# Toeplitz blocks for both halves from one product, a row stage without GpSimd, one-hots for three tiles per instruction

### What does this kernel compute?

```python
def reference(...):
    h = _L0_tok_ref(x, W, b, cls_token, pos_embed)          # patches @ W.T + b, class row ahead, + pos
    h = concat([h, _L0_txt_ref(x_txt, emb0, emb1, emb2, proj1, proj2)], axis=1)
    h = h + _L0_attn_ref(layernorm(h), ...)
    return h + _L0_ffn_ref(layernorm(h), ...)

def _L0_txt_ref(ids, ...):   # three vocabulary ranges; the upper two are 64 wide and projected
    out += where(mask, table[local] (@ proj.T), 0);  return out * sqrt(256)

def _L0_attn_ref(x, ...):    # L = 64 positions, H = 256 channels
    k = _s4_kernel(...)      # r = einsum('abhn,hnm->abhm', v, 1 / (z - w)) * dt
                             # k_f = r00 - r01 * r10 / (1 + r11);  k = irfft(k_f * 2 / (1 + omega))
    out = irfft(rfft(x, 128) * rfft(k, 128))[..., :L]       # causal convolution by channel
    return silu(out + x * D)

def _L0_ffn_ref(x, ...):
    gate = softmax(x @ w_gate.T);  top 2 of 8 -> cw
    h = gelu(einsum('td,edh->teh', x, W1) + b1);  y = einsum('teh,ehd->ted', h, W2) + b2
    return einsum('ted,te->td', y, cw)
```

### Which lines change?

- Patch inputs use six buffers instead of two, gathers run six deep instead of three, and the loops are unrolled.
- The S4 product that GpSimd did moves to VectorE, where it uses the same code as two others.
- One matmul gives a Toeplitz block for all 128 partitions. The basis wraps around, and ScalarE's copy zeroes what the causal convolution must not see, by a 0/1 scale for each partition. The DMAs that copied the blocks are gone.
- Statistics of the patch tiles come ahead of the text loop. GpSimd computes the inverse deviation (and minus mean times it) in four steps; ScalarE normalizes the text tiles, VectorE the patch tiles.
- In the row stage ScalarE makes all high parts and VectorE all low parts, with three buffers in place of two.
- The one-hots of three tiles are built by three instructions of 128 x 768 on 16-bit data, in place of twelve of 128 x 128; TensorE reads them with a stride of six elements.

```diff
-xP_sb = [B[:, 1536 + 768 * s:1536 + 768 * (s + 1)] for s in range(2)]
+xP_sb = [A[:, ARENA - 768 * (s + 1):ARENA - 768 * s] for s in range(NXP)]
...
-basis_sb = sb("basis_sb", [P, 2 * L - 1])
+basis_sb = B[:, 3840:3840 + 4 * L - 1]
+keep_sb = basis_sb[:, 3 * L - 1:4 * L - 1]
...
+hot_lo = [A16[:, 2 * hg_at + HOT * s:2 * hg_at + HOT * (s + 1)].rearrange("p (n u) -> p n u", u=2 * BATCH) for s in range(HOTS)]
+hot_hi = [A16[:, 2 * hg_at + HOT * (HOTS + s):2 * hg_at + HOT * (HOTS + s + 1)].rearrange("p (n u) -> p n u", u=2 * BATCH)
+          for s in range(HOTS)]
+many = A16[:, 2 * hg_at + 2 * HOTS * HOT + 4096:2 * hg_at + 2 * HOTS * HOT + 4096 + HOT].rearrange("p (n u) -> p n u", u=2 * BATCH)
...
-    for s in range(2):
-        sp.dma_start(xP_sb[s], xP[s * P:(s + 1) * P, :]).then_inc(patch_loaded[s], 16)
-    with sp.Fori(1, PT // 2) as i:
-        for s in range(2):
-            sp.wait_ge(S["patch_done"], 2 * i + s - 1)
-            sp.dma_start(xP_sb[s], xP[bass.ds((2 * i + s) * P, P), :]).then_inc(patch_loaded[s], 16)
+    for j in range(PT):
+        if j >= NXP:
+            sp.wait_ge(S["patch_done"], j - NXP + 1)
+        sp.dma_start(xP_sb[j % NXP], xP[j * P:(j + 1) * P, :]).then_inc(patch_loaded[j % NXP], 16)
...
-    quarter = L * D // 4
-    sp.wait_ge(S["toep_ready"], L // 2)
-    for n in range(4):
-        o = OT + quarter * n
-        sp.dma_start(A[64:128, o:o + quarter], A[0:64, o:o + quarter]).then_inc(toep_copied[n], 16)
...
-    s = n % 3
-    if n >= 3:
-    pool.wait_ge(gathered[s], 16 * (n // 3))
-    pool.indirect_dma_start(H3[:, PT + n, :], None, table,
-                bass.IndirectOffsetOnAxis(ap=idx[:, n:n + 1], axis=0)).then_inc(gathered[s], 16)
-pool.wait_ge(S["ca_ready"], 1)
...
-g.add(tt(p4[0], p4[0], p4[1], ALU.add))
-g(tt(p4[2], p4[2], p4[3], ALU.subtract))
-def inv_std(k, st, w):
-    pool.wait_ge(S[f"var{w}_ready"], k + 1)
-    var = mv[st][:, :].rearrange("p (s r) -> p s r", r=2)[:, :, 1]
-    nc.gpsimd.tensor_tensor(veps[st][:, :], var, eps3[:, :], ALU.add).then_inc(S[f"veps{w}"], 1)
-    pool.wait_ge(S[f"veps{w}"], k + 1)
-    nc.gpsimd.tensor_tensor(rstd[st][:, :], veps[st][:, :], expo[:, :], ALU.pow)\
-    .then_inc(S[f"rstd{w}_ready"], 1)
-def masked(k, st, turned):
-    if turned is not None:
-    pool.wait_ge(S["eT_psum"], turned)
-    pool.sem_inc(S["pool_tick"], 1)
...
+    if n >= NGA:
+    pool.wait_ge(gathered[n % NGA], 16 * (n // NGA))
+    pool.indirect_dma_start(H3[:, PT + n, :], None, table, bass.IndirectOffsetOnAxis(ap=idx[:, n:n + 1], axis=0))\
+    .then_inc(gathered[n % NGA], 16)
+def inv_std(q):
+    tt = nc.gpsimd.tensor_tensor
+    c = slice(3 * q, 3 * q + 3)
+    mean, var = [mv2[:, 6 * q:6 * q + 6].rearrange("p (s r) -> p s r", r=2)[:, :, r] for r in range(2)]
+    g = Link(pool, S["inv_step"], 3 * q)
+    pool.wait_ge(S["var_ready"], q + 1)
+    g(tt(veps[:, c], var, eps3[:, :], ALU.add))
+    g(tt(std2[:, c], veps[:, c], expo[:, :], ALU.pow))
+    g(tt(veps[:, c], mean, std2[:, c], ALU.mult))
+    tt(nmr[:, c], veps[:, c], neg3[:, :], ALU.mult).then_inc(S["rstd_ready"], 1)
+def masked(k):
+    if k >= 2:
+    pool.wait_ge(S["eT_psum"], k - 1)
+    for n in range(3 * k, 3 * k + 3):
+    pool.wait_ge(gathered[n % NGA], 16 * (n // NGA) + 16)
+    pool.sem_inc(S["pool_tick"], 1)
+    rows_ = H3[:, PT + 3 * k:PT + 3 * k + 3, 0:64]
     for w in range(2):
-    last = nc.gpsimd.tensor_tensor(e3[st][:, :, w, :], rows_,
-                       m2[:, 1 + w, :].unsqueeze(2).broadcast_to((P, 3, 64)), ALU.mult)
+    last = nc.gpsimd.tensor_tensor(e3[k % 2][:, :, w, :], rows_,
+                       MK[:, 1 + w, 3 * k:3 * k + 3].unsqueeze(2).broadcast_to((P, 3, 64)), ALU.mult)
     last.then_inc(S["e_ready"], 1)
 pool.wait_ge(S["masks_ready"], 1)
-for s in range(3):
-    pool.wait_ge(gathered[s], 16 * TRIPLES)
-masked(0, 0, None)
-masked(1, 1, None)
-with pool.Fori(0, (TRIPLES - 3) // 2) as i:
-    for st in range(2):
-    masked(2 * i + st + 2, st, 2 * i + st + 1)
-    inv_std(2 * i + st, st, "t")
-    inv_std(i, 2, "p")
-masked(TRIPLES - 1, 0, TRIPLES - 2)
-inv_std(TRIPLES - 3, 0, "t")
-inv_std(TRIPLES - 2, 1, "t")
-inv_std(PT // 3 - 1, 2, "p")
-inv_std(TRIPLES - 1, 0, "t")
-for k in range(TRIPLES2):
-    pool.wait_ge(S["xhi_dve" if k % 2 else "xhi_ready"], k // 2 + 1)
-    nc.gpsimd.tensor_tensor(X16[:, 3 * k:3 * k + 3, 1, :], x64[k % 2].rearrange("p (s d) -> p s d", d=D),
-                X16[:, 3 * k:3 * k + 3, 0, :], ALU.subtract).then_inc(S["row_ready"], 1)
+for k in range(4):
+    masked(k)
+for q in range(PT // 3):
+    inv_std(q)
+for k in range(TRIPLES):
+    inv_std(PT // 3 + k)
+    if k + 4 < TRIPLES:
+    masked(k + 4)
...
-        nc.scalar.activation(Tz[0:64, :, 2 * n:2 * n + 2], PS[0:64, 512 * (6 + n % 2):512 * (7 + n % 2)]
-                             .rearrange("p (t h) -> p h t", t=2), ACT.Copy).then_inc(S["toep_ready"], 1)
+        for u in range(2):
+            tt = 2 * n + u
+            last = nc.scalar.activation(Tz[:, :, tt], bank(6 + n % 2, D, D * u), ACT.Copy, scale=keep_sb[:, tt:tt + 1])
+        last.then_inc(S["toep_ready"], 1)
...
+    def norm(q):
+        act.wait_ge(S["rstd_ready"], q + 1)
+        for j in range(3 * q, 3 * q + 3):
+            nc.scalar.activation(x_tile(j), h_tile(j), ACT.Identity, bias=nmr[:, j:j + 1], scale=std2[:, j:j + 1])\
+                .then_inc(S["xn_ready"], 1)
     for k in range(TRIPLES):
-        if 0 < k < TRIPLES - 1:
-            text_copy(k + 1)
+        if k + 2 < TRIPLES:
+            text_copy(k + 2)
         for n in toeplitz_share(k):
             toeplitz_copy(n)
+        if k >= 2:
+            norm(PT // 3 + k - 2)
+    norm(PT // 3 + TRIPLES - 2)
+    norm(PT // 3 + TRIPLES - 1)
...
     def gate_copy(k):
         act.wait_ge(S["xT_psum"], k + 1)
-        if k >= 2:
-            act.wait_ge(S["gate_done"], k - 1)
-        s = k % 2
+        if k >= 3:
+            act.wait_ge(S["gate_done"], k - 2)
+        s = k % 3
         nc.scalar.activation(xT_sb[s], PS16[:, 2048 * s:2048 * s + 1536], ACT.Copy).then_inc(S["xT_ready"], 1)
     def rows_high(k):
-        if k % 2:
-            return
         act.wait_ge(S["x64_ready"], k + 1)
-        nc.scalar.activation(X16[:, 3 * k:3 * k + 3, 0, :], x64[k % 2].rearrange("p (s d) -> p s d", d=D), ACT.Copy)\
+        nc.scalar.activation(X16[:, 3 * k:3 * k + 3, 0, :], x64[k % 3].rearrange("p (s d) -> p s d", d=D), ACT.Copy)\
...
-    dve.sem_inc(S["ca_ready"], 1)
-    for outr, outi, vr, vi in ((s00r, s00i, v00r, v00i), (s01r, s01i, v01r, v01i)):
+    for outr, outi, vr, vi in ((s00r, s00i, v00r, v00i), (s01r, s01i, v01r, v01i), (s10r, s10i, v10r, v10i)):
...
+    def triple_stats(q):
+        if q >= 3:
+            dve.wait_ge(S["var_ready"], q - 2)
+        for j in range(3 * q, 3 * q + 3):
+            v.bn_stats(stats[q % 3][:, 6 * (j % 3):6 * (j % 3) + 6], h_tile(j)).then_inc(S["ln_step"], 1)
+    def triple_aggr(q):
+        dve.wait_ge(S["ln_step"], 3 * q + 3)
         dve.sem_inc(S["dve_tick"], 1)
-        for s in range(3):
...
-        dve.sem_inc(S["dve_tick"], 1)
-        for s in range(3):
-            last = v.bn_aggr(mv[st][:, 2 * s:2 * s + 2], stats[st][:, 6 * s:6 * s + 6])
-        last.then_inc(S[var_ready], 1)
-    def norm3(k, st, count, rstd_ready, signal):
-        dve.wait_ge(S[rstd_ready], count + 1)
-        for s in range(3):
-            v.tensor_scalar(x_tile(3 * k + s), h_tile(3 * k + s), mv[st][:, 2 * s:2 * s + 1],
-                            rstd[st][:, s:s + 1], ALU.subtract, ALU.mult).then_inc(S[signal], 1)
-    def text3(i, st):
-        dve.wait_ge(S["text_done"], i + 1)
-        link = Link(dve, S["h_text"], 6 * i)
-        for s in range(3):
-            n = 3 * i + s
-            link.add(v.scalar_tensor_tensor(out=h_tile(PT + n), in0=h_tile(PT + n), scalar=mk[:, bass.ds(n, 1)],
-                                            in1=text_psum(st, s), op0=ALU.mult, op1=ALU.add))
-        link.sync()
-        stats3(PT // 3 + i, st, link, "vart_ready")
-    def text_norm(i, st):
-        norm3(PT // 3 + i, st, i, "rstdt_ready", "xn_ready")
-    def patch_stats(i):
-        dve.wait_ge(S["h_patch"], 3 * i + 3)
-        stats3(i, 2, Link(dve, S["lnp_step"], 3 * i), "varp_ready")
+        for j in range(3 * q, 3 * q + 3):
+            last = v.bn_aggr(mv2[:, 2 * j:2 * j + 2], stats[q % 3][:, 6 * (j % 3):6 * (j % 3) + 6])
+        last.then_inc(S["var_ready"], 1)
...
-    n3 = TT // 3
-    with dve.Fori(0, (n3 - 3) // 2) as i:
-        for st in range(2):
-            text3(2 * i + st, st)
-        patch_stats(i)
-        for st in range(2):
-            text_norm(2 * i + st, st)
-        norm3(i, 2, i, "rstdp_ready", "xn_ready")
-    text3(n3 - 3, 0)
-    text3(n3 - 2, 1)
-    patch_stats(PT // 3 - 1)
-    text_norm(n3 - 3, 0)
-    text_norm(n3 - 2, 1)
-    norm3(PT // 3 - 1, 2, PT // 3 - 1, "rstdp_ready", "xn_ready")
-    text3(n3 - 1, 0)
-    text_norm(n3 - 1, 0)
+    for q in range(PT // 3):
```

(165 more changed lines are left out.)

10 lines of the change are left out of this document (removed).

### Where does the old version spend its time?

One profiled execution on the slowest core, in us unless ns is written; L12 is line 12 of the kernel. 1 busy time (PEld: TensorE's weight loads), 2 busy tenths in 40 slices (PEclk: granted clock), 3 DMA queues, 4 the chain that ended last, 5 costly groups with the idle time before them and its releaser, 6 DMA issues.

```text
span 1091.6 us, 27590 instructions
## 1 busy us (share of the span) xinstructions
PE 909.3 (83%) x8357; PEld 776.8 (71%) x8358; DVE 704.3 (65%) x1913; ACT 353.7 (32%) x680; POOL 496.8 (46%) x390
## 2 busy tenths in 40 slices
PE   6887867935513189999999999999999999999995
PEld 4664537934502178888888888888888888888884
DVE  8916894699689956666565757565655555565642
ACT  1102434635610043434343434232333333232321
POOL 5773440015400126565655556554546454545543
PEclk9996997965655589999999999999999999999998
DMA  6660034063390036565655555434444443444442
GB/s 183 182 158 1 1 68 88 3 228 122 128 227 8 9 91 133 111 130 114 131 116 127 118 127 108 83 65 80 71 78 68 78 75 71 73 72 78 69 67 29
DMA packets 128656, 102.89 MB, mean 94 GB/s; under 512 B 84219, under 2 KB 116354, under 8 KB 128226
## 3 DMA queue, kind: packets, MB, share of 16 engines
q0 software_dynamic: 26448, 39.21, 20.8%
q1 hardware_dynamic: 78460, 47.49, 17.6%
q10 hardware_dynamic: 23704, 15.65, 5.0%
HBM read 48.86 MB, written 32.49 MB: 75 GB/s over the span
## 4 chain that ended last, share of the span: by engine, by line
PE 66%; DVE 18%; DMA 5%; issue 4%; POOL 4%; ACT 1%; DVEq 1%; SPq 0%; POOLq 0%; ACTq 0%
PE PS L1290 11%; PE PS L1291 10%; PE PS L1292 10%; PE PS L1306 10%; PE PS L1305 10%; PE PS L1307 10%; DMA arena<-in_table,idx 4%; PE PS L1224 3%; DVE arena L1018 2%; DVE arena L904 2%; DVE arena L1017 2%; DVE stats L798 1%; POOL arena L393 1%; DVE stats_all L870 1%; DVE arena L808 1%
## 5 line engine op out<-in xcount | busy, mean ns | idle before, releaser
L476 POOL DMA_INDIRECT out_rows<-arena,sid x128 | 237.0, 1852 | 292.4 <-DVE arena L1108 254.8
L632 ACT ACTIVATE arena<-PS,b_sb 128x256 f32<-128x256 f32 x512 | 215.0, 471 | 436.8 <-PE PS L1292 432.9
L1290 PE MATMUL PS<-arena 128*128 128x256 f16 x1024 | 280.5, 274 | 32.2 <-DMA arena<-arena 18.9
L1291 PE MATMUL PS<-arena 128*128 128x256 f16 x1024 | 280.3, 274 | 0.0
L1292 PE MATMUL PS<-arena 128*128 128x256 f16 x1024 | 280.2, 274 | 0.0
L1306 PE MATMUL PS<-arena 128*128 x1024 | 279.1, 273 | 0.0
L1307 PE MATMUL PS<-arena 128*128 x1024 | 279.1, 273 | 0.0
L1305 PE MATMUL PS<-arena 128*128 x1024 | 279.1, 273 | 0.0
L1100 DVE SCALAR_TENSOR_TENSOR arena<-PS,arena 128x512 f32<-128x512 f32 x64 | 44.3, 691 | 245.0 <-issue 234.2
L462 POOL DMA_INDIRECT arena<-rows,sid x128 | 137.7, 1076 | 126.8 <-DVEq L1056 85.0
L1087 DVE TENSOR_TENSOR arena<-arena 128x512 f16<-128x512 f32 x256 | 177.7, 694 | 8.8
(11 more groups left out here) (222 smaller groups left out, 982.8 us busy)
## 6 DMA issues: line engine op xcount, KB each, us to landing
ring_arena<-in_wts SPq DMA_DIRECT2D x28, 512.0 KB, 3.8
out_rows<-arena ACTq DMA_DIRECT2D x1, 7296.0 KB, 24.5
ring_arena<-in_xP SPq DMA_DIRECT2D x18, 384.0 KB, 3.8
arena<-arena SPq DMA_DIRECT2D x4, 1024.0 KB, 13.5
rows<-arena ACTq DMA_DIRECT2D x1, 3840.0 KB, 14.1
rows<-arena ACTq DMA_DIRECT2D x1, 2304.0 KB, 10.2
arena<-in_wts SPq DMA_DIRECT2D x4, 512.0 KB, 5.7
arena<-rows,sid POOLq DMA_INDIRECT x128, 2.8
```

What stands on the lines that cost most here:

```text
L476: pool.indirect_dma_start(out, bass.IndirectOffsetOnAxis(ap=sid[:, c:c + 1], axis=0), ys[k % 2][:, D * u:D * (u + 1)], None, compute_op=AL ...
L632: nc.scalar.activation(hg[q][:, 256 * c:256 * (c + 1)], bank(2 + q, 256, 256 * c), ACT.Gelu, bias=b1_sb[:, bass.ds(e * FCH + (2 * q + c), 1)],
L1290: t.matmul(dst, hi, xhi[s][:, 256 * c:256 * (c + 1)], start=c == 0, stop=False)
L1291: t.matmul(dst, hi, xlo[s][:, 256 * c:256 * (c + 1)], start=False, stop=False)
```

### How fast was the old version?

| | before |
|---|---|
| median of 3 runs | 1089.6 us (1089.44 to 1090.23) |
| profiled execution, its own time | 1093.42 us |
| its span | 1091.6 us |
| DVE, PE, ACT, POOL busy in 96 to 172 us (text loop, 76 us) | 62.5, 54.9, 26.1, 31.1 us |
| the same in 234 to 298 us (row stage, 64 us) | 51.2, 35.0, 36.4, 31.2 us |
| the same in 314 to 370 us (one-hots, 56 us) | 54.7, 15.6, 4.1, 0 us |
| the same in 384 to 1091 us (experts, 707 us) | 409.5, 678.5, 242.6, 369.0 us |
| granted TensorE clock in these four | 0.90, 0.55, 0.50, 0.99 |

### What did the forecast say?

TensorE was taken as the bound once the experts run, so only the first 384 us could move. Front 3, rows 3 and one-hots 11 sum to 17 us off 1089.6, giving 1072 us, range 1052 to 1088.

### Did it help?

New time over old: 0.9669, so faster.

The changed kernel takes 1054.0 us (median of 4 runs, 1052.8 to 1055.6) against 1089.9 us (4 runs) on the same chip: ratio 0.9669, 95% interval 0.9652 to 0.9686, 35.9 us less.

What follows compares the result with a forecast made beforehand.

Steps and rivals of the forecast that it cites:

- the front: Start up to the convolution: S4 result about 17 us earlier, slower text loop gives most back, about 3 us stay.
- the row stage: Rows ahead of the gates: VectorE needs 2.1 us a triple, ScalarE becomes the bound, gain 2 to 4 us.
- the one-hots with their set-up: One-hot building on VectorE: 44 us falls to 32 us, about 11 us faster with two set-up copies.
- the experts: Stage after the first 384 us: TensorE is the bound there and the change leaves it alone.
- two at a time: One-hots on VectorE: 16-bit operands pass at double rate, 32 us in all; taken at three in four.
- the price of one instruction: One-hots on VectorE: a two-source op of 768 takes 0.55 us at double rate, 0.95 us at fp32 rate.
- the S4 result near 78 us: Front: with GpSimd's product on VectorE, the S4 result is ready about 17 us earlier.
- the text loop's new ring: Text loop: masks wait behind an earlier triple's inverse deviation on GpSimd; a turn takes about 7.3 us, formerly 5.5.
- ScalarE's triple: Row stage: ScalarE, doing every high part, needs 1.44 + 0.84 us a triple with handovers and becomes the bound.
- The slower side: Whole kernel: one-hots at full rate (+11) and front ring of 8 us a turn (+3 net), about 1100 us; slower 0.09.

### Why the direction was right and the size wrong

The change was forecast to save 17 us, leaving 1072; it saved 35.9, leaving 1054.0. All three stages that were to gain gained, and each gained more than forecast. In the two traces the front gives 13.4 us (forecast 3), the row stage 10.2 (forecast 3), the one-hots with their set-up 16.4 (forecast 11), together 40.0 where 17 were forecast; the experts nothing, as forecast. The front thus accounts for 10.4 of the 23 us that the forecast missed, the row stage for 7.2 and the one-hots for 5.4. The traces are of executions 40.6 us apart, the medians 35.9, so each of the three gains can be a few us too large.

**Main cause 1, the one-hots (16.4 us).** Three two-source instructions of 768 elements on VectorE take the place of twelve narrow ones, in a layout where six neighbouring 16-bit values lie innermost in every operand. A batch takes 1.41 us instead of 2.3, nineteen times. The same three instructions with one value repeated innermost took 948 ns each instead of 553, and the kernel 20.1 us more; the stretch then took 49.6 us, longer than the 44.0 of the kernel before, so that fewer and wider instructions alone gained nothing. That the 16-bit data would pass two at a time was the forecast, at three in four. The Trainium skill, "VectorE: DVE Perf Modes", section "What auto-detection actually checks", asks for every tensor to be 16-bit with step 1 or -1; by that rule the repeated value must lose the rate, and these two runs agree (553 and 948 ns). The term that was mis-sized is the price of one instruction: 0.55 us was the right duration, but they follow each other every 0.47 us, which over 57 of them is 4.6 us of the 5.4 missed; the stretch took 26.8 instead of 32 us.

**Main cause 2, the S4 product off GpSimd (13.4 us in the front).** It had stood behind 39 gathers, and VectorE waited 26.4 us for it. With that product alone put back on GpSimd, the wait was 26.2 us again and the kernel took 13.7 us more, all that the front had gained. The forecast had this step right: the S4 result near 78 us, some 17 us earlier (VectorE's last step of it ends at 77.9 instead of 95.0 us).

**The step that failed: the text loop's new ring.** The forecast saw that on GpSimd the masks of a later triple of text tiles now wait behind the inverse deviation of an earlier one, which waits for an update that itself needs earlier masks, and it is so: with the masks issued first, the ring left the chain and the kernel took 13.3 us less. But the forecast priced a turn of this ring at 7.3 us, so that the loop would give back 14 of the 17 us, and the chain shows 6.35, later 6.18. The parts, forecast and measured: aggregation 0.5 and 0.23, update 1.4 and 1.27, projection 1.4 and 1.31, masks 1.1 and 0.98, transposes 0.5 and 0.55, inverse deviation 1.9 and 1.6 (its fourth step overlaps with the hand-over to the masks), the handovers 0.5 and about 0.4. All but the transposes were priced too high. For aggregation, update and masks the forecast's figures are what the mean durations in the kernel before add up to (3 x 160, 3 x 471, 2 x 544 ns), while such instructions follow each other sooner than that. The eight turns from 91.9 to 142.5 us took 50.6 instead of 58.4 us, which is 7.8 of the 10.5 us by which the convolution came earlier than forecast (79.5 instead of 90 us behind the S4 result). So from the first Toeplitz product to the convolution the new loop lasts about as long as the old one (75.3 against 74.7 us). Of the 17.1 us by which the S4 result came earlier, 13.4 reach the convolution; 3.1 are lost ahead of the loop, where TensorE is still at a projection until 81 us when the result is there at 77.9.

**The row stage (10.2 us, 3 forecast).** Forecast: ScalarE takes over as the bound with 1.44 us for the copy of the turned rows, 0.84 for the high parts and handovers, some 2.4 us a triple against 2.5 before. Measured: VectorE gets through the last 16 triples in 31.1 us, 1.94 each, where it had needed 40.5, 2.53 each, and ScalarE, the bound as forecast, follows at 2.07. The term that was mis-sized is ScalarE's triple: the sum of its mean durations (0.88 + 1.49 = 2.37 us) is above its pace of 2.07 us, since each of its instructions starts some 0.15 us before the one ahead ends. Over 19 triples the difference of 0.33 us between 2.4 and 2.07 is 6 of the 7 us missed. That is the same error as in the one-hots. The cause of the gain is GpSimd's leaving. Beside it 10 of 57 VectorE instances of 0.4 us lasted 1.7 us, about one GpSimd instruction long. With the low parts back on GpSimd the stage took 56.3 us with three buffers and 59.9 with two, against 51.1; with VectorE on the low parts two buffers did as well as three (51.4), so that at two buffers GpSimd's leaving is worth 8.5 us. The Trainium skill, "SBUF — State Buffer", section "SBUF: two separate sides", calls the port pair that VectorE and GpSimd share an exclusive lock and not a split of bandwidth; an unchanged median of 402 to 409 ns beside a longest of 1.7 to 1.8 us agrees with that.

**The slower side** of the forecast, near 1100 us, had the one-hots without the double rate (+11 us) and a longer ring (+3). The run with one value repeated innermost shows what the first would have been: 49.6 us for the one-hots, 5.6 more than in the kernel before and not 11, since here too the instructions follow each other sooner than they last (0.87 against 0.95 us). Even then the kernel stayed below the one before (ratio 0.9853).

What stays open: how the 5 us between the difference of the two traces and that of the medians spread over the stages. Not tried by themselves were the six patch buffers and six gathers in flight (now that the product does not stand behind them), the normalization on ScalarE, and the Toeplitz blocks for all 128 partitions from one product. Of the last the traces show only that the DMA copies did not hold up the convolution in the kernel before (the first of four had landed by 161.0 us, and TensorE waited until 170.9 for VectorE's normalization), and that ScalarE's copies of the blocks went from 19.5 to 35.0 us of work; no run shows what it gained or cost.

### What carries over to other kernels?

Price a run of short instructions by the distance between their starts, not by the sum of their durations: here 0.47 against 0.55 us and 2.07 against 2.37, and adding up such parts along a ring turned 6.3 into 7.3 us. For a 16-bit two-source instruction on VectorE put something that varies innermost in every operand, even if a consumer then reads with a stride; repeating one value innermost cost 0.4 us in each instruction of 768 elements. And when an engine leaves a hand-over, look at what now stands ahead of what in another's queue: exchanging two independent steps on GpSimd (masks ahead of the inverse deviation) was worth 13 us more.

### What did the runs show of the hardware?

A VectorE operation of 256 fp32 elements (about 0.4 us) was either untouched by GpSimd's subtraction of 768 (1.65 us) or held until 0.15 us behind its end: in the kernel before 402 ns in the median, 1.71 to 1.73 us in 10 of 57 instances and nothing in between; without GpSimd 409 in the median and 414 at most.

TensorE's reading of the one-hots with a stride of six elements made a product of 128 x 128 last 353 ns in the median, against 314 with the contiguous layout, at the same granted clock of 0.50. The changed kernel, then the one with the contiguous layout:

```profile
L1237 PE MATMUL PS<-arena x114: 349/353/360, 301.2 to 327.4; 128*128 128x128 f16 x114
```

```profile
L1237 PE MATMUL PS<-arena x114: 286/314/315, 301.4 to 348.8; 128*128 128x128 f16 x114
```

It cost nothing here, as TensorE was busy 21.6 of the 26 us from 300 to 326 us and VectorE all of them.

In the kernel with the S4 product back on GpSimd, the granted clock was 0.50 (the 1.2 GHz level) from 111 to 114 us and again from 125 to 128, and 0.97 between and after. A projection took 2.58 us in those two stretches and 1.31 in the others. Ahead of the first TensorE had waited 6.5 us for the masks, ahead of the second 1.3 us. The two projections together lasted 2.5 us longer, which is that much of this kernel's late convolution; in the changed kernel's loop the chain has no projection of 2.6 us.
